# Attention with a value matmul split per head, and the boundary query placed after the key-norm groups

### Which function is being tuned?

```python
q = q * cos_pos + _rotate_half_interleaved(q) * sin_pos
k = k * cos_pos + _rotate_half_interleaved(k) * sin_pos
scores = einsum('bhqd,bhkd->bhqk', q, k) / sqrt(HD)
ctx = einsum('bhqk,bhkd->bhqd', softmax(scores), v)
...
x = _layernorm(x + attn(x, Wq, bq, Wk, bk, Wv, bv))
...
xr = mu_r * x + (1.0 - mu_r) * x_prev
xk = mu_k * x + (1.0 - mu_k) * x_prev
out = sigmoid(xr @ W_r.T) * (square(relu(xk @ W_k.T)) @ W_v.T)
x = _layernorm(x + out)
```

### Which lines change?

The value matmul of the last two chunks of a tile was one operation for both heads, and is now one operation for each head, each tracked by its own PSUM bank. At the end of a head pair, the four key-norm groups now come before the boundary query; the tail stays behind it, and the spill stays last.

```diff
--- before.py
+++ after.py
@@ -819,23 +819,21 @@
     def _pv(hp, qi, c):
         qoff, qn = cfg.QT[qi]
         buf = hp % 2
-        def pv(e, c=c, qn=qn, buf=buf):
-            r = None
-            for h in range(2):
+        for h in range(2):
+            def pv(e, c=c, qn=qn, buf=buf, h=h):
                 r = e.matmul(ps_c[h][0:65, 0:qn],
                              v_aug[buf].rearrange("p (k x) -> p k x", k=KC)
                              [:, c, h * 65:h * 65 + 65],
                              pt_sb[:, (c % 4) * 1024 + h * qn:
                                    (c % 4) * 1024 + (h + 1) * qn],
                              start=(c == 0), stop=(c == KC - 1))
-            return r
-        wr = [trk("ctx0"), trk("ctx1")] if c in (0, KC - 1) else []
-        ev = sB.op("tensor", pv,
-                   reads=[trk(f"pt{c % 4}"), trk(f"v_aug{buf}")],
-                   writes=wr)
-        if not wr:
-            trk("ctx0").note_write(ev)
-            trk("ctx1").note_write(ev)
+                return r
+            wr = [trk(f"ctx{h}")] if c in (0, KC - 1) else []
+            ev = sB.op("tensor", pv,
+                       reads=[trk(f"pt{c % 4}"), trk(f"v_aug{buf}")],
+                       writes=wr)
+            if not wr:
+                trk(f"ctx{h}").note_write(ev)
 
     def emit_boundary(hp):
         buf = hp % 2
@@ -1054,10 +1052,12 @@
                 emit_attention_qtile(hp, qi, fit, per_c)
         for f in fit:
             f()
-        emit_boundary(hp)
         for f in postk:
             f()
-        for f in postf:
+        for f in postf[:-1]:
+            f()
+        emit_boundary(hp)
+        for f in postf[-1:]:
             f()
         emit_ctx_spill(hp)
```

### What does the profiler show before the change?

How to read it: one execution, slowest core, us unless ns; L and a number is a source line. 1 busy time by engine, 2 the same in 40 slices (tenths; PEclk the granted TensorE clock), 3 DMA queues, 4 the chain that set the end, 5 groups by cost and what they waited for, 6 DMA issues and landing times.

```text
span 4328.5 us, 53052 instructions; the slowest of 8 cores (4304.0 to 4328.5 us)
## 1 busy us (share of the span) xinstructions
PE 3078.7 (71%) x19254; PEld 1151.2 (27%) x19520; DVE 1055.4 (24%) x2455; ACT 2413.0 (56%) x2303; POOL 291.2 (7%) x292
## 2 busy tenths in 40 slices
PE   1544678878887888788878878887888788205655
PEld 1222222222222222222322222222222222102322
DVE  2333522212221221222122212221221000035443
ACT  0222067757775778477667757775777688101111
POOL 0111100010000001000100010010001000121110
PEclk9666899989998999799899989998999899557678
DMA  7442421111111110211011111101110000231010
GB/s 220 152 160 107 161 72 49 49 40 49 49 40 55 54 49 20 70 49 49 21 69 59 40 50 49 49 30 60 50 58 11 11 1 1 79 121 44 30 59 39
DMA packets 80349, 262.77 MB, mean 61 GB/s; under 512 B 6242, under 2 KB 40290, under 8 KB 61410
## 3 DMA queue, kind: packets, MB, share of 16 engines
q1 hardware_dynamic: 77282, 242.59, 16.4%
q0 software_dynamic: 2816, 16.78, 0.9%
HBM read 225.27 MB, written 34.08 MB: 60 GB/s over the span
## 4 chain that ended last, share of the span: by engine, by line
PE 41%; ACT 30%; issue 6%; DVE 6%; DMA 4%; POOL 1%; DVEq 1%; ACTq 0%; SPq 0%; POOLq 0%
ACT pt_sb L771 29%; PE ps_c L756 12%; PE ps_stB L745 5%; PE ps_b L559 5%; PE ps_b L597 5%; PE ps_stA L745 4%; PE ps_d L1234 2%; PE ps_d L1260 2%; PE ps_c L864 1%; DMA xf_b<-xT_spill 1%; PE ps_b L661 1%; DVE ctxT_f L789 1%; PE ps_b L919 1%; PE ps_c L796 1%; DMA ctxg<-ctx_spill 1%
## 5 line engine op out<-in xcount | busy, mean ns | idle before, releaser
L771 ACT ACTIVATE pt_sb<-ps_stA,mhat_sb 128x1024 bf16<-128x1024 f32 x1024 | 1139.5, 1113 | 424.0 <-PE ps_c L756 260.9
L771 ACT ACTIVATE pt_sb<-ps_stB,mhat_sb 128x1024 bf16<-128x1024 f32 x1024 | 1139.9, 1113 | 264.9 <-PE ps_c L756 239.2
L756 PE MATMUL ps_c<-pt_sb,v_aug 128*65 128x512 bf16 x3968 | 1239.8, 394 | 0.0
L745 PE MATMUL ps_stB<-qT,kT 64*64 64x512 bf16 x4096 | 428.4, 404 | 179.6 <-ACT pt_sb L771 172.6
L745 PE MATMUL ps_stA<-qT,kT 64*64 64x512 bf16 x4096 | 430.1, 405 | 147.9 <-ACT pt_sb L771 134.8
L756 PEld LDWEIGHTS ps_c<-pt_sb,v_aug 128*65 128x65 bf16 x3968 | 279.4, 110 | 455.9 <-issue 455.9
L745 PEld LDWEIGHTS ps_stB<-qT,kT 64*64 64x64 bf16 x4096 | 136.5, 104 | 599.9 <-issue 593.9
L745 PEld LDWEIGHTS ps_stA<-qT,kT 64*64 64x64 bf16 x4096 | 136.0, 104 | 585.4 <-issue 578.1
L652 POOL TENSOR_TENSOR ksq<-kT 128x512 bf16<-128x512 bf16 x112 | 115.7, 1039 | 2384.7 <-DVE kT L588 2370.7
L559 PE MATMUL ps_b<-xf_b,wkv_sb 128*128 128x512 bf16 x784 | 206.7, 408 | 63.8 <-DMA xf_b<-xT_spill 56.3
L573 DVE TENSOR_SCALAR kpre<-ps_b,bk_sb 128x512 bf16<-128x512 f32 x112 | 84.1, 751 | 637.3 <-PE ps_b L559 637.3
(11 more groups left out here) (142 smaller groups left out, 2212.2 us busy)
## 6 DMA issues: line engine op xcount, KB each, us to landing
xf_b<-xT_spill SPq DMA_DIRECT2D x128, 1024.0 KB, 4.8
xst_f<-x_full SPq DMA_DIRECT2D x16, 2048.0 KB, 9.9
xT_spill<-xfT_st POOLq DMA_DIRECT2D x16, 1024.0 KB, 4.3
ctx_spill<-ctx_hp SPq DMA_DIRECT2D x8, 1088.0 KB, 6.0
xo_c<-x_own SPq DMA_DIRECT2D x17, 512.0 KB, 4.5
ctxg<-ctx_spill SPq DMA_DIRECT2D x17, 512.0 KB, 3.8
xst_f<-x_own SPq DMA_DIRECT2D x4, 2048.0 KB, 10.3
out<-xo_c SPq DMA_DIRECT2D x16, 512.0 KB, 2.6
```

Source lines behind the costliest of these rows:

```text
L745: r = e.matmul(ps_st[g].rearrange("p (b n) -> p b n", b=2) [half * 64:half * 64 + 64, h, 0:qn], kT2[buf][h * 64:h * 64 + 64, c * 128 + hal ...
L756: r = e.matmul(ps_c[h][0:65, 0:qn], v_aug[buf].rearrange("p (k x) -> p k x", k=KC) [:, cp, h * 65:h * 65 + 65], pt_sb[:, (cp % 4) * 1024 + ...
L771: sB.op("scalar", lambda e, g=g, c=c, hp=hp: e.activation(pt_sb[:, (c % 4) * 1024:(c % 4) * 1024 + 1024], ps_st[g][:, 0:1024], AF.Exp, bia ...
```

### How long did it take before?

| | before |
|---|---|
| median of 3 runs | 4321.47 us (4318.43 to 4330.0) |
| profiled execution: time / span of the slowest core | 4330.0 / 4328.5 us |
| PE busy | 3078.7 us (71%) |
| ACT busy | 2413.0 us (56%) |
| DVE busy | 1055.4 us (24%) |
| PE's and ACT's share of the chain that ended last | 41% and 30% |

### Did it help?

Slower: a run takes 1.1% more time than it did.

| | before | after |
|---|---|---|
| median of 12 runs each | 4324.44 us | 4365.60 us |
| ratio of the undisturbed runs | | 1.0109, 95% interval 1.0077 to 1.0142 |
| profiled execution: time / span of the slowest core | 4330.0 / 4328.5 us | 4363.32 / 4361.8 us |
| PE / ACT / DVE busy | 3078.7 / 2413.0 / 1055.4 us | 3090.3 / 2410.0 / 1057.2 us |

The account below looks back on a forecast made before the run. Attention was taken as bounded by ScalarE's exponentials, with gaps at query tile ends and head-pair steps. Terms 48.6 - 6.7 - 0.8 = 41 us took 4321.5 to about 4362 us, range 4340 to 4374.

Parts of the forecast that it names:

- The memset before the boundary row's write: At the head-pair boundary: the memset moves from 946.8 us some 10.4 us later, and the spill with it.
- wk: Weight load queued behind the spill: issued at 962.1 instead of 951.7 us, landing 7.2 us later; slack before was 2.3 us.
- The key projection: Start of the next head pair: runs 8.1 us later at each of six steps, 48.6 us more.
- The new bias: Head-pair boundary: exponent bias ready about 0.8 us earlier, kept as a gain only at the seventh step, without loads behind.
- The split: End of each of 32 query tiles: the copy of head 0 starts 0.21 us sooner, 6.7 us off.
- The strongest way to the other side: Head-pair boundary: spill and wk land in the tail's shadow, both gains stand (6.7 + 7 x 0.8 us), 4309 us; faster 0.06.

Follow-up runs that it names:

- the move alone: The kernel before with only the boundary query moved behind the four key-norm groups, value matmuls not split: median 4372.72 us, ratio 1.0093.
- the split alone: The changed kernel with the old order at the end of a head pair, last value matmuls still one per head: median 4314.45 us, ratio 0.9993.

### Why was the prediction right?

The forecast was 4362 us, slower by 41; measured were 4365.60 against 4324.44 us, slower by 41. That these agree to the microsecond is partly luck: the lowest runs differ by 43 us, the ratio leaves 33 to 61 us open, and two terms of the forecast were off by 0.5 and 0.8 us per step and nearly cancelled (below). The mechanism is the one that was forecast.

**The main cause** is the place of one DMA in a queue. At the end of a head pair ctx_hp is spilled to memory from SyncE, behind the write of the boundary query's row, and the loads of wk, wv and xf_b for the next pair stand behind the spill in the same queue. With the four key-norm groups put ahead of the boundary query, that row is ready about 10 us later: the spill is issued 30.7 instead of 20.6 us after the last value matmuls, and the key projection, which stands early in TensorE's order and holds up the scores behind it, starts 8.0 us later at each of six steps. That is 48 us. It is shown from both sides. In the kernel before, with all computation where it was and only the spill held back until the next pair's exponent bias is written, the key projection came at the same 47.9 us and the kernel was slower by 1.24% (0.62 to 1.85). In the changed kernel, with only the issuing engine of the spill changed to GpSimd, it came at 38.4 us, and the five runs that can be compared took 4304.88 to 4324.57 us, the middle one 4308.26, where the kernel before took 4318.80 to 4325.16 (ratio 0.9975, 0.9947 to 1.0002). So the new order on the computing engines costs nothing in sum; nor does the traffic of a late spill, which ran beside the loads there.

The Trainium skill, "DMA: Bandwidth & Descriptors", section "Anatomy of one DMA — SWDGE (gpsimd) path", says that a DMA engine never waits on a semaphore: the wait is done by the sequencer that issues, before it dispatches. The section is about GpSimd's path, the sentence about DMA engines in general; taken for SyncE too, it means that a spill that waits holds back every DMA that SyncE would issue after it. The trace agrees: in the kernel after, SyncE issues wk 0.47 us behind the spill, at 963.61 us, for a buffer that nothing had used during the last head pair; with the spill on GpSimd it issued wk at 853.12 us.

**The steps, one by one.**
- The memset before the boundary row's write was to move by some 10.4 us. The mechanism was right; at the first step it went from 16.2 to 26.2 us after the last value matmuls, 10.1 later, of which the split takes 0.2 off. The issue of wk moved by 9.9 us on average on core 0.
- wk was to land 7.2 us after its issue, and to have had 2.3 us of slack before. Now from its issue to its cast it took 8.6 us at the first step on core 2 and 8.0 on average on core 0. So only 1.5 of the 9.9 us were absorbed, and the cast came 8.4 us later; 0.4 of that was won back behind it. A shift forecast 0.5 us too large and a slack forecast 0.8 us too large gave nearly the right difference.
- The key projection was to start 8.1 us later at each of six steps: measured 7.0 to 8.5 by core, mean 8.0.
- The new bias was to be ready 0.8 us earlier: with the move alone it was, at the first step (29.7 against 30.5 us after the last value matmuls); with the split's share it is 1.1 us. It gains nothing where loads follow, as ScalarE then does two exponentials and waits again.
- The split was to save 0.21 us at each of 32 tile ends: it saved 0.22, 0.70 down to 0.48. ScalarE's wait at the starts of the 32 tiles fell from 142.9 to 136.8 us, 6.1 us; with the split alone it was 136.6, with the move alone 142.5. The total time of the split alone, a ratio of 0.9993 (0.9952 to 1.0034), can't show a difference this small; its lowest run was 9.6 us below that of the kernel before.

The strongest way to the other side, that the spill and the loads hide behind the tail and 4309 us come out, didn't happen; the forecast had followed the chain of the queue and found only 2.3 us of slack for a shift of ten. Freed of its queue, by the issue from GpSimd, the same order did come out there: 4308 us in the middle, some 14 us below the kernel before beside it, where that way of the forecast had 12.

### What carries over to other kernels?

When a stretch is reordered, look in the DMA queue for what waits on it, and then for what stands behind that in the queue: a store that waits holds back loads that have nothing to do with it. The slack to compare with the shift is that of the load behind the store, not that of the store. Put such a store behind the prefetches, or on another engine's queue, before moving its producer later; here both brought the key projection back to about 38 us after the last value matmuls, and the second made up the whole loss.

### What did the runs show that was not expected?

One item more in a list of 178 fillers, spread evenly over 256 chunks, cost about 27 us. With the spill behind the loads as an additional filler the kernel took 4331.42 us, lowest 4328.55; with the spill inside an existing filler, the same otherwise, 4303.97 us, lowest 4303.68 (on another chip; the lowest of the kernel before was 4317.19 us on the first and 4318.80 on the second). The key projection came at about 38 us in both, and the rest of a head pair, equal work, took 362.0 against 357.2 us on average. So the count and spacing of the fillers makes the difference, and not the place of the spill in its queue. Which chunks the fillers met was not looked into, and why it costs time stays open.

A spill of 1088 KB beside the wv and xf_b loads landed 11 to 12 us after its issue, where with the wk load behind it in the queue it took 5.8. Yet the key projection came no later for it: issued from GpSimd, it left 8.8 us from the exponent bias to the key projection, against 9.1 in the kernel before. The wk load took 6.1 us when it went out well ahead of the spill and 8.0 in the kernel after, right behind it.
